# Fewer expert tiles, split first loads, and another order of scatters, fills and context loads in a two-layer Perceiver kernel

### What is the reference?

```python
def _L0_xattn_ref(q, k, v, Wq, bq, Wk, bk, Wv, bv, Wo, bo):   # 16 heads of 16
    logits = jnp.einsum('bqhd,bkhd->bhqk', heads(q @ Wq + bq), heads(k @ Wk + bk)) / 4
    attn = softmax(where(causal, logits, -inf))
    return merge(attn @ heads(v @ Wv + bv)) @ Wo + bo
def _L0_attn_ref(x, bv_q, bv_k, bv_v):       # q, k, v = x * sign(bv_*); causal sigmoid attention
    ...
def _L0_ffn_ref(x, ...):                     # 12 experts, two chosen per token, and one shared MLP
    ys = _geglu(xf @ Ws1 + bs1) @ Ws2 + bs2
    top_val, top_idx = top_k((xf @ Wr + br) / 1.5, 2)
    w = weights(softmax(top_val), top_idx)
    yE = _geglu(xf @ We1[e] + be1[e]) @ We2[e] + be2[e]       # hidden 768
    return ys + sum_e(w[e] * yE[e])
def _L1_xattn_ref(q, kv, Wq, Wkv, Wc):       # scores over 257 context rows, argmax row per token,
    mem = take_along_axis(kv, argmax(scores))                  # attention over the chosen rows
    ...
def _L1_attn_ref(x, Wq, Wk, Wv, Wo):         # causal softmax attention with rotary q and k
    ...
def _L1_ffn_ref(X, W1, b1, W3, b3, W2, b2, Wg, bg, Wf, bf):    # 8 experts, two chosen per token
    gating = softmax(X @ Wg + bg)
    h = silu((X @ W1[e] + b1[e]) * (X @ W3[e] + b3[e]))        # hidden 512
    mixed = sum_topk(gating[e] * (h @ W2[e] + b2[e]))
    return mixed @ Wf + bf
x = x + _L0_xattn(_layernorm(x), ctx, ctx); x = x + _L0_attn(_layernorm(x)); x = x + _L0_ffn(_layernorm(x))
x = x + _L1_xattn(_layernorm(x), ctx);      x = x + _L1_attn(_layernorm(x)); x = x + _L1_ffn(_layernorm(x))
```

### What does the change do?

- The tile counts become floor((pairs + experts * 127) / 128): 43 and 39. The loop's end and the tile order are fitted to odd counts.
- The first loads are split. The first x tile, the identity and row mask, the first context tile and Wk0 go first; engines wait for the parts that they use. The sign vectors, before loaded and prepared at the start, are prepared at the start of the second attention.
- The context has four buffers, and three tiles of it are issued with the first loads.
- The router's scatters of layer 1 sit one tile per step in steps 10 to 15, two in step 16, and four in step 18 behind that step's root.
- The addresses of the zero fills (pad_at) are computed ahead of the last group's positions. The fills are issued ahead of the first weight load; in layer 1 half of them go to ScalarE's queue.
- In the third attention the load of V's spread is one step later than its store, and stands ahead of that step's store.

```diff
-M0_TILES = PAIRS // P + E0
-M1_TILES = PAIRS // P + E1
+M0_TILES = (PAIRS + E0 * (P - 1)) // P
+M1_TILES = (PAIRS + E1 * (P - 1)) // P
...
-        CT = sb("CT", [P, 2, C2, P])
+        CT = sb("CT", [P, 4, C2, P])
...
-            run_steps(eng, first, n + 1, body, n - 2)
+            run_steps(eng, first, n + 1, body, (n - 2) // 2 * 2)
...
-            return at.par(d) * (n // 2) + at.half(d)
+            return at.par(d) * ((n + 1) // 2) + at.half(d)
...
+        def clear_pads(eng, m, experts):
+            eng.wait_ge(ms[m]["table"], 1)
+            for e in experts:
+                at = eng.value_load(pad_at[0:1, e:e + 1], min_val=0, max_val=CAP * MOE[m]["E"] * P - P)
+                eng.dma_start(sorted_rows[m][bass.ds(at, P), :], zeros[:]).then_inc(ms[m]["pad"], 16)
...
-            sp.dma_start(X[:, 0:4, :], a["x"][:, 0:4, :]).then_inc(s_x[0], 16)
-            sp.dma_start(cst[:], a["cst"]).then_inc(s_load[0], 16)
-            for n in wname[:4]:
-                sp.dma_start(W[n], a[n]).then_inc(s_load[0], 16)
-            sp.dma_start(qk_bias[:], a["qk_bias"]).then_inc(s_load[0], 16)
-            sp.dma_start(rows0[:], a["rows0"].to_broadcast([P, 2, D])).then_inc(s_load[0], 16)
-            sp.dma_start(sign_cols[:], a["sign_cols"]).then_inc(s_load[0], 16)
-            sp.dma_start(sign_v[:], a["sign_v"].to_broadcast([P, D])).then_inc(s_load[0], 16)
-            for q in range(1, 4):
-                sp.dma_start(X[:, 4 * q:4 * q + 4, :], a["x"][:, 4 * q:4 * q + 4, :]).then_inc(s_x[q], 16)
+            def load_x(t0, t1):
+                sp.dma_start(X[:, t0:t1, :], a["x"][:, t0:t1, :]).then_inc(s_x[X_LOADS.index((t0, t1))], 16)
+            def load_ctx(t):
+                sp.dma_start(CT[:, t % 4, :, :], a["ctx32"][:, t:t + 1, :, :]).then_inc(s["ctx"][t % 2], 16)
+            def load_w(n):
+                sp.dma_start(W[n], a[n]).then_inc(s_first[{"Wk0": "Wk0", "Wo0": "late"}.get(n, "qv")], 16)
+            load_x(0, 1)
+            sp.dma_start(cst[:, 0:FIRST_CST], a["cst"][:, 0:FIRST_CST]).then_inc(s_first["ident"], 16)
+            load_ctx(0)
+            load_w("Wk0")
+            sp.dma_start(qk_bias[:], a["qk_bias"]).then_inc(s_first["ident"], 16)
+            load_w("Wq0")
+            load_w("Wv0")
+            load_x(1, 4)
+            load_ctx(1)
+            sp.dma_start(rows0[:], a["rows0"].to_broadcast([P, 2, D])).then_inc(s_first["cst"], 16)
+            sp.dma_start(cst[:, FIRST_CST:], a["cst"][:, FIRST_CST:]).then_inc(s_first["cst"], 16)
+            load_ctx(2)
+            load_w("Wo0")
+            sp.dma_start(sign_cols[:], a["sign_cols"]).then_inc(s_first["late"], 16)
+            sp.dma_start(sign_v[:], a["sign_v"].to_broadcast([P, D])).then_inc(s_first["late"], 16)
+            load_x(4, 16)
...
-                if k == 0 and live(tf):
+                if k == 0 and tf >= 1 and live(tf + 2):
                     wait(sp, "v_ps", 0, tf - 1)
-                    sp.dma_start(CT[:, tf % 2, :, :], a["ctx32"][:, one(tf), :, :]).then_inc(s["ctx"][tf % 2], 16)
+                    load_ctx(tf + 2)
...
-                    store_v(ta)
-                    load_v(ta - 1)
-                elif live(ta):
-                    u = ta % 2
-                    wait(sp, "v_sb", k, ta + 1)
-                    wait_dma(sp, "vb", k, ta - 2)
+                    store_v(k, ta)
+                    load_v(k, ta - 1)
+                elif k == 2:
+                    load_v(k, ta - 1)
+                    store_v(k, ta)
+                else:
+                    store_v(k, ta)
+                    load_v(k, ta)
+            def store_v(k, t):
+                if live(t):
+                    u = t % 2
+                    wait(sp, "v_sb", k, t + 1)
+                    wait_dma(sp, "vb", k, t - 2)
...
-                    wait_dma(sp, "vd", k, ta)
-                    wait(sp, "o_ps", k, ta - 1)
+            def load_v(k, t):
+                if live(t):
+                    u = t % 2
+                    wait_dma(sp, "vd", k, t)
+                    wait(sp, "o_ps", k, t - 1)
...
+                clear_pads(sp, m, range(0, MOE[m]["E"], 1 if m == 0 else 2))
                 sp.wait_ge(q["table"], 2)
                 load_if_new(expert(m, 0), None, W1[:, 0, 0:MOE[m]["W1"].shape[2]], MOE[m]["W1"], q["w1"][0])
-                clear_pads(m)
...
-            SCATTER_EARLY = {11: (1,), 12: (3,), 15: (5,), 16: (7,), 18: (8, 9)}
-            SCATTER_LATE = {10: (0,), 11: (2,), 14: (4,), 15: (6,), 18: (10, 11)}
+            SCATTER_EARLY = {10: (0,), 11: (1,), 12: (2,), 13: (3,), 14: (4,), 15: (5,), 16: (6, 7)}
+            SCATTER_LATE = {18: (8, 9, 10, 11)}
...
-            act.wait_ge(s_load[0], 16 * 9)
             act.wait_ge(s_clear, 5)
-            nc.scalar.activation(sign_cols[:], sign_cols[:], ACT.Sign).then_inc(s_sign, 1)
-            nc.scalar.activation(sign_v[:], sign_v[:], ACT.Sign).then_inc(s_sign, 1)
+            def take_signs():
+                act.wait_ge(s_first["late"], 48)
+                nc.scalar.activation(sign_cols[:], sign_cols[:], ACT.Sign).then_inc(s_sign, 1)
+                nc.scalar.activation(sign_v[:], sign_v[:], ACT.Sign).then_inc(s_sign, 1)
...
+                    act.wait_ge(s_first["ident"], 32)
+                    act.wait_ge(s_prep, 2)
+                if k == 1 and st == -1:
+                    take_signs()
+                if k == 1 and st == 0:
                     act.wait_ge(s_prep, 6)
...
+                    clear_pads(act, 1, range(1, E1, 2))
...
             def prepare():
-                dve.wait_ge(s_load[0], 16 * 9)
+                dve.wait_ge(s_first["ident"], 32)
+                nc.vector.tensor_scalar(k_bias[:], const("row_mask"), qk_bias[:, 2:3], None, ALU.mult).then_inc(s_prep, 1)
                 nc.vector.tensor_copy(ident_bf[:], const("ident")).then_inc(s_prep, 1)
+            def prepare_mask():
+                dve.wait_ge(s_first["cst"], 32)
                 nc.vector.tensor_copy(causal_bf[:], const("causal")).then_inc(s_prep, 1)
+            def prepare_signs():
                 dve.wait_ge(s_sign, 2)
                 nc.vector.tensor_tensor(sign_qk[:], sign_cols[:, 0, :], sign_cols[:, 1, :], ALU.mult).then_inc(s_prep, 1)
-                dve.wait_ge(s_prep, 4)
+                dve.wait_ge(s_prep, 5)
                 nc.vector.tensor_tensor(sign_mask[:], const("row_mask").unsqueeze(1).to_broadcast([P, C2, HG]),
                                         sign_qk[:].unsqueeze(2).to_broadcast([P, C2, HG]), ALU.mult).then_inc(s_prep, 1)
-                nc.vector.tensor_scalar(k_bias[:], const("row_mask"), qk_bias[:, 2:3], None, ALU.mult).then_inc(s_prep, 1)
                 dve.wait_ge(s_prep, 6)
...
+                if k == 0 and st == 1:
+                    prepare_mask()
+                if k == 1 and st == 0:
+                    prepare_signs()
...
+                        if ta == 0:
+                            dve.wait_ge(s_first["cst"], 32)
...
+                if t1 == NT:
+                    nc.vector.tensor_tensor(pad_at[0:1, 0:E], ROUTE_CNT[m][0:1, :], const("ebase", 1)[:, 0:E], ALU.add
+                                            ).then_inc(q["table"], 1)
...
-                dve.wait_ge(q["rank_ps"], G)
-                nc.vector.tensor_tensor(pad_at[0:1, 0:E], ROUTE_CNT[m][0:1, :], const("ebase", 1)[:, 0:E], ALU.add
-                                        ).then_inc(q["table"], 1)
+                q, E, n = ms[m], MOE[m]["E"], MOE[m]["n"]
...
-            pe.wait_ge(s_load[0], 16 * 9)
+            pe.wait_ge(s_first["ident"], 32)
...
-                    pe.wait_ge(s_prep, 6)
+                    pe.wait_ge(s_prep, 4)
...
+                        if k == 0 and to == 0:
+                            pe.wait_ge(s_first["late"], 48)
...
+                            pe.wait_ge(s_first["qv"], 32)
...
+                        if ta == 0:
+                            pe.wait_ge(s_first["Wk0"], 16)
                         wait_dma(pe, "ctx", 0, ta)
                         wait(pe, "kb", 0, ta)
-                        project(bank[2][:, 0:2 * P], W["Wk0"], CT[:, ta % 2, :, :]).then_inc(s["k_ps"], 1)
+                        project(bank[2][:, 0:2 * P], W["Wk0"], CT[:, ta % 4, :, :]).then_inc(s["k_ps"], 1)
```

More of the change, by code:

```diff
@@ L76 @@
 CONST, WHERE = constants()
+FIRST_CST = WHERE["row_mask"][1]
 ATTN = (0, 1, 2, 3)
@@ L82 @@
     "ctx": (0,), "bias": (0,), "k_ps": (0, 2), "k_sb": (0,), "q_ps": (0, 2), "q_sb": (0, 2),
-    "qk_ps": (3,), "rope": (3,), "rot": (3,), "qt_ps": (3,), "qt_sb": (3,),
+    "qk_ps": (3,), "rope": (3,), "rot": (3,), "qt_ps": (3,),
     "v_ps": (0, 3), "v_sb": ATTN, "vb": ATTN, "kb": ATTN, "kb1": (0, 1), "sc_ps": ATTN, "mx": (0, 2, 3), "sub": (0, 2, 3),
@@ L267, in wait_dma @@
             need(eng, s[name][t % 2], dma_count(name, k, t))
-        s_load = [new_sem(f"s_load{i}") for i in range(4)]
+        s_load = [None] + [new_sem(f"s_load{i}") for i in range(1, 4)]
         s_prep = new_sem("s_prep")
@@ L274, in build @@
```

(33 more changed lines are left out.)

### Where does the old version spend its time?

How to read it: one execution, slowest core, us unless ns; L and a number is a source line. 1 busy time by engine, 2 the same in 40 slices (tenths; PEclk the granted TensorE clock), 3 DMA queues, 4 the chain that set the end, 5 groups by cost and what they waited for, 6 DMA issues and landing times.

```text
span 1291.8 us, 31322 instructions
## 1 busy us (share of the span) xinstructions
PE 1120.4 (87%) x10904; PEld 939.8 (73%) x10904; DVE 567.6 (44%) x1815; ACT 473.7 (37%) x1322; POOL 241.0 (19%) x297
## 2 busy tenths in 40 slices
PE   3998689999999999999977887798871899999956
PEld 3886466557999999999965666466651899998943
DVE  3786564542222222222226765477754222322243
ACT  2665563111222222222213444476530344434411
POOL 2121341540000000000015441133434000000044
PEclk9998887999999999999997999899975899999978
DMA  5322225143352138131445664011113535244234
GB/s 170 82 70 52 76 65 166 66 163 126 121 171 73 49 97 286 57 122 49 150 152 163 195 182 123 20 45 49 55 44 130 177 117 164 74 129 140 82 90 122
DMA packets 112799, 144.20 MB, mean 112 GB/s; under 512 B 49712, under 2 KB 98480, under 8 KB 107824
## 3 DMA queue, kind: packets, MB, share of 16 engines
q1 hardware_dynamic: 104336, 121.79, 31.1%
q0 software_dynamic: 6912, 18.88, 4.5%
q10 hardware_dynamic: 1440, 2.13, 0.5%
HBM read 109.19 MB, written 33.56 MB: 111 GB/s over the span
## 4 chain that ended last, share of the span: by engine, by line
PE 70%; DMA 8%; issue 7%; DVE 6%; ACT 4%; POOL 3%; SPq 2%; DVEq 0%; POOLq 0%
PE ps L1743 13%; PE pq L1743 7%; PE pk L1743 7%; PE po L1752 6%; PE pp L1752 6%; DMA W<-in_W 4%; PE py L1455 3%; PE ps L1485 2%; PE pq L1448 2%; PE pq L1455 2%; PE po L1589 2%; PE px L1455 2%; PE px L1441 2%; PE pp L1520 2%; DMA GY<-expert_rows,packed 2%
## 5 line engine op out<-in xcount | busy, mean ns | idle before, releaser
L1366 DVE SCALAR_TENSOR_TENSOR HB<-ps,W,GS 128x128 f32<-128x128 f32 x424 | 129.3, 347 | 297.5 <-PE ps L1743 297.5
L1743 PE MATMUL ps<-XT,W 128*128 128x128 f32 x1696 | 224.7, 276 | 0.0
L1743 PEld LDWEIGHTS ps<-XT,W 128*128 128x128 f32 x1696 | 207.2, 193 | 0.0
L615 POOL DMA_INDIRECT GY<-expert_rows,packed x64 | 63.1, 985 | 661.8 <-DMA expert_rows<-YS 641.3
L651 ACT COPY XT<-px 128x256 f32<-128x256 f32 x148 | 55.1, 372 | 266.8 <-PE px L1441 265.8
L1743 PE MATMUL pq<-XT,W 128*128 128x128 f32 x848 | 113.7, 277 | 5.1 <-DMA W<-in_W 5.1
L1743 PE MATMUL pk<-XT,W 128*128 128x128 f32 x848 | 112.2, 275 | 2.1 <-DMA W<-in_W 2.1
L1743 PEld LDWEIGHTS pq<-XT,W 128*128 128x128 f32 x848 | 104.0, 193 | 7.0 <-issue 5.2
L865 ACT ACTIVATE GS<-pk,W 128x128 f32<-128x128 f32 x212 | 66.2, 363 | 113.0 <-PE pk L1743 113.0
L1743 PEld LDWEIGHTS pk<-XT,W 128*128 128x128 f32 x848 | 103.2, 192 | 2.6 <-DMA W<-in_W 2.0
L865 ACT ACTIVATE GS<-pq,W 128x128 f32<-128x128 f32 x212 | 66.2, 363 | 94.5 <-PE pq L1743 94.5
(11 more groups left out here) (222 smaller groups left out, 1802.7 us busy)
## 6 DMA issues: line engine op xcount, KB each, us to landing
W<-in_W SPq DMA_DIRECT2D x12, 1542.0 KB, 7.1
CXT<-in_ctxT SPq DMA_DIRECT2D x16, 1028.0 KB, 4.9
XS<-sorted_rows SPq DMA_DIRECT2D x84, 128.0 KB, 2.0
b<-in_b SPq DMA_DIRECT2D x84, 128.0 KB, 3.0
expert_rows<-YS SPq DMA_DIRECT2D x84, 128.0 KB, 2.7
W<-in_W SPq DMA_DIRECT2D x9, 1028.0 KB, 6.0
W<-in_W SPq DMA_DIRECT2D x12, 768.0 KB, 6.0
v_rows<-VS SPq DMA_DIRECT2D x48, 136.0 KB
```

Source lines behind the costliest of these rows:

```text
L615: nc.gpsimd.indirect_dma_start(out=GY[:, t % 2, c, :], out_offset=None, in_=expert_rows[m], in_offset=bass.IndirectOffsetOnAxis(ap=packed[ ...
L1366: last = nc.vector.scalar_tensor_tensor(out=HB[:, u, 2 * r + i, :], in0=bank[3 + par][:, i * P:(i + 1) * P], scalar=bias, in1=GS[:, par, i ...
L1743: last = mm(bank[bk][:, i * P:(i + 1) * P], W1[:, u, col:col + P], XT[:, u, c, :], start=(c == 0), stop=(c == 1))
```

### How long did it take before?

| | us |
|---|---|
| median of three runs | 1296.99 (1295.36 to 1298.84) |
| profiled execution, its time | 1293.79 |
| profiled execution, its span | 1291.8 |
| PE busy | 1120.4 (87%) |
| DVE, ACT, POOL busy | 567.6, 473.7, 241.0 |
| mean granted TensorE clock, share of full speed | 0.933 |
| timeline: the first score (L1485) starts at | 25.89 |
| timeline: the first transpose of layer 1's experts starts at | 1005.04 |
| transfers: a weight of 1028 KB in layer 1's experts, issue to landing | 6.0 |

### What happened to the run time?

Run time went down by 4.3%.

The changed kernel takes 1238.58 us (median of four runs, 1238.17 to 1241.48), beside 1296.17 us for the kernel before (four runs). The ratio on record is 0.9568, with a 95% interval of 0.9539 to 0.9596 (the two medians alone divide to 0.9556).

The account below looks back on a forecast made before the run. Bounds: TensorE waiting for first loads and context tiles, busy almost without a gap in both expert stages, idle before the second until sorted rows arrive. Tiles 13 + start 14 + first rows 11 = 38 us, to 1259 us, range 1250 to 1271.

Parts of the forecast that it names:

- The third attention: Layer 1's cross attention, where V's load moves one step later: the forecast had no term for it.
- The first rows of layer 1's experts: Before the second expert stage: fills leave the path, routing ends earlier, first rows near 993 us, not 1005: 11 us.
- The expert tiles: Both expert stages: one tile less in each, 7.95 us and an estimated 5.3 us, together 13 us on the path.
- The start: First loads: projections start some 6 us in, score waits for constants near 12 us, one 3.6 us wait goes: 14 us.
- The way to a slower kernel: Router steps 10 to 16: scatters ahead of the normalisation's root cost 20 us, only 13 us come off: 1304 us.

### Why was the prediction right in its direction and wrong in its size?

The change made the kernel 57.6 us faster (1296.17 to 1238.58 us, ratio 0.9568); 38 us were forecast, with a range of 1250 to 1271 us. By the traces of the two kernels, whose spans differ by 54.9 us, four parts make it up: 12.9 us at the start, 14.7 us of expert tiles, 12.0 us in the third attention and 15.3 us up to the first rows of layer 1's experts. **The step that failed is a term that the forecast put at nothing: the third attention, where one order in the transfer queue was worth about 12 us. With V's load put back into the step of its store alone, the changed kernel takes 1252.27 us, 13.7 us more; with that order alone in the kernel before, 1282.24 us beside 1292.84, 10.6 us less.** The other terms are off by 4.3 us (the first rows), 1.7 us (the tiles) and -1.1 us (the start): 38 + 12.0 + 4.9 = 54.9 us.

- **The third attention: missed.** The forecast held no term for it, though the diff moves a load there and the trace of the kernel before lists 11.3 us in which TensorE waits at the context score, ten times, with no engine named as the cause. In each step the queue issued a context tile of 1028 KB, then V's small store, then waited up to 5.2 us for that store to land (48.7 us in 12 waits) and could issue the next context tile only after that. A turn of the queue took 7.92 us on average and 8.97 us at the longest, and TensorE's step could be no shorter on average than the context tiles came: each score started 4.9 to 6.1 us behind the issue of its tile, the time the tile takes to land. With the load one step later the store goes out ahead of the context tile, the queue waits at most 2.4 us for it (16.3 us in 13 waits), and a turn takes 6.86 us; the stage, from its first to its last context score, goes from 109.7 to 97.7 us. The Trainium skill (DMA: Bandwidth & Descriptors, "Queues, rings and completion order") says that each DMA engine consumes the descriptors of one ring in ring order, though a later one may finish before an earlier one. The trace fits the first half: a store issued 0.53 us behind a context load was awaited for 4.1 us on average, and that load takes 4.9 us to land at the median.
- **The first rows of layer 1's experts: right in kind, short by 4.3 us, and with the shares of the fills and the scatters the wrong way round.** Forecast: the eight zero fills, 8.53 us of queue time, leave the path, and the router's end gains a few us; 11 us in all. Measured: from the last context score of the third attention to the fetch of the first rows the kernel takes 952.11 - 761.1 = 191.0 us instead of 1001.20 - 794.9 = 206.3, 15.3 us less, of which 11.4 come ahead of the router's last ranking and 3.9 behind it. With the old order of scatters alone the changed kernel takes 1254.97 us, 16.4 us more; with the old fills alone 1245.68 us, 7.1 us more, and the rows are fetched only 4.5 us later. Two things were mis-sized. The old scatters stood not only ahead of the last root but, in four steps, between the router's root and the rotary sum that TensorE needs; it waited 6.9 us for that sum before and not at all after. And once the fills are out of the way the last scatter's landing holds the rows: 946.71 + 4.61 = 951.3 us, with the fetch at 952.11. The 16.4 us are more than the order itself gained here, because in that run TensorE did the same 1916 products of the stage at a lower granted clock (0.85 beside 0.90), which took 6.9 us; the idle time that came back is 8.1 us.
- **The expert tiles: right.** Forecast: two tiles less, 7.95 + 5.3 = 13 us, all on the path. The trace gives 8.9 and 5.8 us for the two stages, and with 44 and 40 tiles put back the kernel takes 1253.89 us, 15.3 us more. Where TensorE is busy without a gap, a tile costs its period.
- **The start: right in its sum, partly by luck.** Forecast 14 us; the lead at the first expert product is 12.9 us. The forecast had the first score come near 12 us instead of 25.89, which alone is 13.9 us, and one wait of 3.6 us for a context tile go; that adds up to 17.5 us, and it took 14. The first context projection starts at 5.85 us instead of 16.58, but the constants hold TensorE's second step to 13.76 us, and the first score comes at 18.58 us: 7.3 us, about half. From the first to the second score the kernel then takes 25.00 - 18.58 = 6.4 us instead of 37.31 - 25.89 = 11.4, 5.0 us less, as no context tile is waited for there (3.6 us before). With TensorE waiting for all first loads the kernel takes 1244.31 us, 5.7 us more, and 3.8 us of lead are lost at the first expert product. The rest of the 12.9 was not split further.
- **The way to a slower kernel: did not happen.** It had single scatters ahead of the normalisation's root delay eight tiles, 20 us in all. In the changed kernel the three steps with scatters from 854.54 to 876.40 us take 7.3 us each, beside 7.2 us for a step ahead of the scatters: GpSimd had the room.

### What carries over to other kernels?

An idle wait that comes back in every step of a stage deserves a cause, even where the profile names none: look at what the transfer queue itself waits for. In a queue that issues in program order, a wait for a store's landing delays every load behind it; here it paid to do the load that depends on the store one step later, and to issue the small store ahead of the big load. On an engine that shares its program between side work and the critical loop, place side work behind what the other engines wait for in that step: the place can be worth more than the amount. And an idle wait of TensorE can cost more than its own length, when the clock granted behind it is lower.

### What was not expected of the hardware?

- V's store, 128 rows of 17 numbers, was awaited for up to 5.2 us when issued behind a context tile of 1028 KB, and for at most 2.4 us when issued ahead of it.
- The last scatter took 4.61 us from its issue to its landing in the changed kernel, with a weight of 1028 KB issued 2.1 us ahead of it on another queue. Whether the weight load is what stretches it was not tried.
- An indirect scatter takes GpSimd 0.96 us, and the next one starts 1.27 us after its start; the sixteen behind the last root of the changed kernel, 927.57 to 947.67 us, are 20 us of GpSimd, and they now set the start of layer 1's experts.
- The same wait of 1.7 us for the rotary sum was followed by products of 0.66 us at the full granted clock in the kernel before, and by products of 1.11 us at the lower level with the old order of scatters in the changed kernel. What decides between the two wasn't tried.
